# Four tiles per weight slice in every opening projection, with raw keys and queries copied out of PSUM

## The edit

All four opening tiles follow each weight slice in all four projections. ScalarE copies the raw keys and queries of these tiles out of PSUM into buffers that are idle then (`outt` slots 4 and 5, `xf` slots 2 and 3, and `sT` for query tile 0), so that a bank is free after the copy; squares and scaling read the copies. TensorE begins with 20 products on zeros, written into `pS`, and the turns of x tiles 2 and 3 come at slices 2 and 3. Behind the opening, tile 4's projections come in the order values, feed-forward, keys, queries. GpSimd clips the first four feed-forward tiles; the bias load moves to the GpSimd queue behind wfT, the loads of x tiles 4 and 5 wait for key and query slices, and Wo is issued right behind Wq. Every engine's order is changed to match.

```diff
@@ -73,15 +73,14 @@
     add(("x", 3), 7, "x_turned", 4)
     for t in range(LEAD):
         first("v", "v_ev", t)
-    for t in range(2):
+    for t in range(LEAD):
         first("y", "y_ev", t)
     add(("b", 0), 7, "z_done", 1)
-    for t in range(2, LEAD):
-        first("y", "y_ev", t)
     for t in range(LEAD):
-        first("k", "kh_done", t)
+        first("k", "k_raw", t)
     for t in range(LEAD):
-        first("q", "qh_done", t)
+        first("q", "q_raw", t)
+
     def score(t):
         for i in range(4):
             turn(("s", t, i), "masked", 4 * t + i + 1)
@@ -94,12 +93,12 @@
         todo = attended(t, ntl)
         turn(("b", t), "z_done", t - LEAD + 2)
         if t == LEAD:
+            pair("v", "v_ev", t)
+            pair("y", "y_ev", t)
+            score(0)
             pair("k", "kh_done", t)
+            context(0)
             pair("q", "qh_done", t)
-            score(0)
-            pair("v", "v_ev", t)
-            context(0)
-            pair("y", "y_ev", t)
             pair("w", "w_add", 0)
         elif len(todo) == 2:
             score(todo[0])
...
@@ -244,10 +245,19 @@
     rq_done = new_sem("rq_done")
     spad_ev = new_sem("spad_ev")
     frees = {n: new_sem(n) for n in ("x_turned", "z_done", "kh_done", "qh_done", "v_ev", "y_ev", "w_add",
-                                      "masked", "ctx_ev")}
+                                      "masked", "ctx_ev", "k_raw", "q_raw")}
     def slot(buf, t, n, c0=0, c1=D):
         return buf[:, (t % n) * D + c0:(t % n) * D + c1]
+
+    def raw(kind, t, c0, c1):
+
+
+        if kind == "q" and t == 0:
+            return sT[:, 2 * c0:2 * c1].bitcast(F32)
+        if t < 2:
+            return slot(outt, LEAD + t, OS, c0, c1)
+        return slot(xf, t, XS, c0, c1)
     def turns(t, n, first=0):
@@ -283,11 +293,10 @@
                                    ident[:, :])
             ins.then_inc(bank_full, 1)
-        def slices(kind, W, tiles, there=None):
-
-            for di in range(NT):
-                if there is not None:
-                    there(di)
+        def slices(kind, W, tiles, d0, d1, there):
+
+            for di in range(d0, d1):
+                there(di)
                 for t in tiles:
                     for j in range(2):
                         key = (kind, t, j)
@@ -301,9 +310,12 @@
                         if di == NT - 1:
                             ins.then_inc(bank_full, 1)
+        def busy(n):
+
+            for _ in range(n):
+                pe.matmul(pS[:, :], sT[:, 0:128], sT[:, 0:512], start=True, stop=True)
+
         def value_slice(di):
-            if di >= 4 and di - 2 < LEAD:
-                turn_x(di - 2)
             pe.wait_ge(wv_landed[di], 16)
         def ffn_slice(di):
@@ -410,39 +422,42 @@
                                     start=False, stop=True, skip_group_check=True)
             ins.then_inc(state_full, 1)
+        pe.wait_ge(zeros_done, 1)
+        busy(20)
         pe.wait_ge(ident_done, 1)
         turn_x(0)
+        busy(2)
         turn_x(1)
-        slices("v", Wv, (0, 1), value_slice)
-        for t in range(2, LEAD):
-            xnT_ready(t)
-            project("v", Wv, t, 0)
-            project("v", Wv, t, 1)
-        slices("y", Wf, (0, 1), ffn_slice)
+        busy(3)
+        slices("v", Wv, (0, 1), 0, 2, value_slice)
+        turn_x(2)
+        slices("v", Wv, (0, 1), 2, 3, value_slice)
+        turn_x(3)
+        slices("v", Wv, (2,), 0, 3, value_slice)
+        slices("v", Wv, (3,), 0, 3, value_slice)
+        slices("v", Wv, (0, 1, 2, 3), 3, 8, value_slice)
+        slices("y", Wf, (0, 1), 0, 3, ffn_slice)
+        slices("y", Wf, (2, 3), 0, 3, ffn_slice)
+        slices("y", Wf, (0, 1, 2, 3), 3, 8, ffn_slice)
+        slices("k", Wk, (0, 1), 0, 4, key_slice)
         first_betas()
-        for t in range(2, LEAD):
-            project("y", Wf, t, 0)
-            project("y", Wf, t, 1)
-        slices("k", Wk, (0,), key_slice)
-        for t in range(1, LEAD):
-            project("k", Wk, t, 0)
-            project("k", Wk, t, 1)
-        slices("q", Wq, (0,), query_slice)
-        for t in range(1, LEAD):
-            project("q", Wq, t, 0)
-            project("q", Wq, t, 1)
+        slices("k", Wk, (2, 3), 0, 4, key_slice)
+        slices("k", Wk, (0, 1, 2, 3), 4, 8, key_slice)
+        slices("q", Wq, (0, 1), 0, 4, query_slice)
+        slices("q", Wq, (2, 3), 0, 4, query_slice)
+        slices("q", Wq, (0, 1, 2, 3), 4, 8, query_slice)
         t = LEAD
         beta_logits(t)
+        project("v", Wv, t, 0)
+        project("v", Wv, t, 1)
+        project("y", Wf, t, 0)
+        project("y", Wf, t, 1)
+        scores(0)
         project("k", Wk, t, 0)
         project("k", Wk, t, 1)
+        context(0)
         project("q", Wq, t, 0)
         project("q", Wq, t, 1)
-        scores(0)
-        project("v", Wv, t, 0)
-        project("v", Wv, t, 1)
-        context(0)
-        project("y", Wf, t, 0)
-        project("y", Wf, t, 1)
         mix(0)
         for t in range(LEAD + 1, LEAD + 4):
             a, b = attended(t, NTL)
@@ -525,6 +540,21 @@
                 act.wait_ge(sum_done, n - 1)
             act.activation(sq[:, (n % 2) * 512:(n % 2 + 1) * 512], bank(key), AF.Square).then_inc(sq_done, 1)
+        def keep(kind, t):
+            if kind == "q" and t > 0:
+                act.wait_ge(frees["kh_done"], 2 * t + 2)
+            for j in range(2):
+                act.wait_ge(bank_full, fill[(kind, t, j)] + 1)
+                act.copy(raw(kind, t, j * 512, j * 512 + 512), bank((kind, t, j))).then_inc(frees[kind + "_raw"], 1)
+
+        def square_kept(kind, t, n):
+            for j in range(2):
+                act.wait_ge(frees[kind + "_raw"], 2 * t + j + 1)
+                if n + j >= 2:
+                    act.wait_ge(sum_done, n + j - 1)
+                act.activation(sq[:, j * 512:(j + 1) * 512], raw(kind, t, j * 512, j * 512 + 512),
+                               AF.Square).then_inc(sq_done, 1)
+
         def rk_of(t):
             c = slice((t % 2) * H, (t % 2 + 1) * H)
             act.wait_ge(guard_k, t + 1)
@@ -569,33 +599,48 @@
         rstd_of(LEAD)
         normalise(LEAD)
         beta_of(0, 0, LEAD * H)
+        keep("k", 0)
+        keep("k", 1)
+        square_kept("k", 0, 0)
+        keep("k", 2)
+        keep("k", 3)
+        square_kept("k", 1, 2)
+        rk_of(0)
+        square_kept("k", 2, 4)
+        rk_of(1)
+        square_kept("k", 3, 6)
+        rk_of(2)
         rstd_of(LEAD + 1)
+        rk_of(3)
+        n = 2 * LEAD
+        keep("q", 0)
+        square_kept("q", 0, n)
+        keep("q", 1)
+        square_kept("q", 1, n + 2)
+        rq_of(0)
+        keep("q", 2)
+        keep("q", 3)
+        rq_of(1)
         normalise(LEAD + 1)
-        n = 0
-        for t in range(LEAD):
-            square(("k", t, 0), n)
-            square(("k", t, 1), n + 1)
-            n += 2
-            rk_of(t)
-        for t in range(LEAD):
-            square(("q", t, 0), n)
-            square(("q", t, 1), n + 1)
-            n += 2
-            rq_of(t)
         t = LEAD
+        v_evac(t, 0)
+        v_evac(t, 1)
+        square_kept("q", 2, n + 4)
+        rq_of(2)
+        square_kept("q", 3, n + 6)
+        rq_of(3)
+        n += 2 * LEAD
         beta_of(t, (t % LEAD) * H, (t % LEAD + 1) * H)
         square(("k", t, 0), n)
         square(("k", t, 1), n + 1)
         rk_of(t)
+        ctx_evac(0, 0)
+        ctx_evac(0, 1)
+        spad_evac(0)
         square(("q", t, 0), n + 2)
         square(("q", t, 1), n + 3)
         n += 4
         rq_of(t)
-        v_evac(t, 0)
-        v_evac(t, 1)
-        ctx_evac(0, 0)
-        ctx_evac(0, 1)
-        spad_evac(0)
         rstd_of(t + 2)
         normalise(t + 2)
         for t in range(LEAD + 1, LEAD + 4):
@@ -693,8 +738,11 @@
         def scaled(dst, key, by, name):
             c0 = (key[1] % 2) * H + key[2] * 8
-            src = bank(key).rearrange("p (a c) -> p a c", c=DH)
-            v.tensor_tensor(dst.rearrange("p (a c) -> p a c", c=DH), src,
+            if key[1] < LEAD:
+                src = raw(key[0], key[1], key[2] * 512, key[2] * 512 + 512)
+            else:
+                src = bank(key)
+            v.tensor_tensor(dst.rearrange("p (a c) -> p a c", c=DH), src.rearrange("p (a c) -> p a c", c=DH),
                             by[:, c0:c0 + 8].unsqueeze(2).broadcast_to([128, 8, DH]),
                             ALU.mult).then_inc(frees[name], 1)
@@ -725,6 +773,8 @@
             for i in range(4):
                 key = ("s", t, i)
                 v.wait_ge(bank_full, fill[key] + 1)
+                if t == 0 and i == 0:
+                    v.wait_ge(frees["qh_done"], 2)
                 if i == 0 and t > 0:
                     v.wait_ge(bank_full, fill[("c", t - 1, 1)] + 1)
                 v.tensor_tensor(sT[:, i * 512:(i + 1) * 512].rearrange("p (a c) -> p a c", c=TL),
@@ -735,6 +785,10 @@
         def ffn(t, j):
             key = ("y", t, j)
```

(108 more changed lines are left out.)

## What the kernel has to compute

```python
xn = _layernorm(x)
q, k = _l2norm((xn @ Wq).reshape(B, L, 16, 64)), _l2norm((xn @ Wk).reshape(B, L, 16, 64))
v = (xn @ Wv).reshape(B, L, 16, 64)
beta = sigmoid(xn @ Wb + bb)
scores = einsum('blhd,bthd->bhlt', q, k) * beta * tril
attn = einsum('bhlt,bthe->blhe', scores, v).reshape(B, L, D) @ Wo
ffn = clip((xn @ (2 * (weights >= 0) - 1).T) * scale + bias, -100, 100)
return x + attn + ffn        # x: 16 x 2048 x 1024, float32
```

## Baseline

| what | before |
|---|---|
| time, median of 3 runs | 663.45 us (663.43 to 663.82) |
| profiled execution | 664.7 us, span of its slowest core 663.1 us |
| spans of the 8 cores | 659.5 to 663.1 us |
| granted TensorE clock, by core | 0.987 to 0.994 |
| TensorE (PE) busy | 630.6 us, 95% |
| VectorE (DVE) busy | 436.5 us, 66% |
| ScalarE (ACT) busy | 255.7 us, 39% |
| GpSimd (POOL) busy | 50.9 us, 8% |
| chain that ended last | PE 82%, DMA 7%, DVE 5%, issue 2%, ACT 2%, POOL 1% |

### Its profile

One profiled execution on the slowest core, in us unless ns is written; L12 is line 12 of the kernel. 1 busy time (PEld: TensorE's weight loads), 2 busy tenths in 40 slices (PEclk: granted clock), 3 DMA queues, 4 the chain that ended last, 5 costly groups with the idle time before them and its releaser, 6 DMA issues.

```text
span 663.1 us, 14385 instructions; the slowest of 8 cores (659.5 to 663.1 us)
## 1 busy us (share of the span) xinstructions
PE 630.6 (95%) x4832; PEld 304.6 (46%) x4832; DVE 436.5 (66%) x820; ACT 255.7 (39%) x599; POOL 50.9 (8%) x78
## 2 busy tenths in 40 slices
PE   2769979999999999999999999999999999999996
PEld 1324434444444444444444444444444444444443
DVE  4258777667666766666677667667666666766565
ACT  2303433433334344443333444343444433344330
POOL 5060020001010000000000000000000000000000
PEclk9879998999999999999999999999999999999999
DMA  8999999574575665655655765666557566544434
GB/s 186 209 268 175 118 147 175 125 185 103 130 174 112 118 124 120 134 128 128 113 115 116 129 136 128 128 112 118 129 117 133 128 109 132 114 110 99 109 81 112
DMA packets 117382, 88.26 MB, mean 133 GB/s; under 512 B 99648, under 2 KB 99648, under 8 KB 117312
## 3 DMA queue, kind: packets, MB, share of 16 engines
q1 hardware_dynamic: 106800, 58.22, 39.4%
q0 software_dynamic: 10512, 29.14, 26.4%
HBM read 55.12 MB, written 16.78 MB: 108 GB/s over the span
## 4 chain that ended last, share of the span: by engine, by line
PE 82%; DMA 7%; DVE 5%; issue 2%; ACT 2%; POOL 1%; ACTq 0%; DVEq 0%; SPq 0%; POOLq 0%
PE pB L339 57%; PE pB L352 16%; DMA outt<-wfT 6%; PE pB L400 3%; PE pB L367 3%; PE pB L389 2%; DVE ssq L684 1%; PE pS L409 1%; DVE ssk L684 1%; DVE qh L697 1%; PE pB L331 1%; POOL Wv L893 1%; ACT sq L526 1%; DVE outt L741 1%; DMA qT<-qh 0%
## 5 line engine op out<-in xcount | busy, mean ns | idle before, releaser
L352 PE MATMUL pB<-Wo,ctxT 128*128 128x512 bf16 x512 | 115.7, 379 | 1.3 <-ACT ctxT L548 1.1
L339 PE MATMUL pB<-Wq,xnT 128*128 128x512 bf16 x488 | 114.8, 380 | 0.0
L339 PE MATMUL pB<-Wk,xnT 128*128 128x512 bf16 x488 | 110.3, 380 | 0.0
L339 PE MATMUL pB<-Wv,xnT 128*128 128x512 bf16 x472 | 108.2, 382 | 0.6 <-DVE qh L697 0.4
L339 PE MATMUL pB<-Wf,xnT 128*128 128x512 bf16 x472 | 106.7, 379 | 0.0
L526 ACT ACTIVATE sq<-pB 128x512 f32<-128x512 f32 x126 | 74.5, 597 | 69.6 <-PE pB L339 66.6
L730 DVE TENSOR_TENSOR sT<-pB,mask 128x512 bf16<-128x512 f32 x128 | 79.3, 682 | 0.8 <-PE pB L367 0.3
L352 PEld LDWEIGHTS pB<-Wo,ctxT 128*128 128x128 bf16 x512 | 49.8, 98 | 61.4 <-issue 1.9
L339 PEld LDWEIGHTS pB<-Wv,xnT 128*128 128x128 bf16 x472 | 46.2, 98 | 57.8 <-issue 3.3
L684 DVE TENSOR_REDUCE ssq<-sq 128x8 f32<-128x512 f32 x64 | 43.4, 684 | 43.3 <-ACT sq L526 42.9
L339 PEld LDWEIGHTS pB<-Wf,xnT 128*128 128x128 bf16 x472 | 45.7, 98 | 54.6
(11 more groups left out here) (83 smaller groups left out, 448.8 us busy)
## 6 DMA issues: line engine op xcount, KB each, us to landing
xf<-x SPq DMA_DIRECT2D x32, 512.0 KB, 5.1
outt<-x POOLq DMA_DIRECT2D x31, 512.0 KB, 7.1
out<-outt SPq DMA_DIRECT2D x31, 512.0 KB, 2.9
outt<-wfT POOLq DMA_DIRECT2D x8, 512.0 KB, 28.0
Wv<-wv POOLq DMA_DIRECT2D x8, 256.0 KB, 15.5
Wk<-wk POOLq DMA_DIRECT2D x8, 256.0 KB, 18.1
Wq<-wq POOLq DMA_DIRECT2D x8, 256.0 KB, 27.2
Wo<-wo POOLq DMA_DIRECT2D x8, 256.0 KB, 10.2
```

The lines of the kernel that those rows point to most:

```text
L339: ins = pe.matmul(b, slot(xnT, t, XTS, di * 128, di * 128 + 128), W[:, di * D + j * 512:di * D + j * 512 + 512], start=(di == 0), stop=(di ...
L352: ins = pe.matmul(b, slot(ctxT, t, CS, c * 128, c * 128 + 128), Wo[:, p * D + j * 512:p * D + j * 512 + 512], start=(c == 0), stop=(c == P ...
```

## Measured

New time over old: 1.0129, so slower.

The changed kernel took 671.65 us (median of 4 runs, 668.03 to 677.48) beside 663.63 us for the kernel before (4 runs, 663.43 to 664.58): a ratio of 1.0129, 95% interval 1.0093 to 1.0165. It is slower, by 1.3%. In some runs the cores of one die show a lower granted clock and the time is longer; ratios and intervals leave such runs out.

A forecast was written before the change was run, and what follows sets the result against it. Ahead of the main loop, feed-forward weight, TensorE's projections, then VectorE's head norms bound it. Queries 7.1 us sooner (2 us more gained, 2 lost), a longer VectorE chain leaving 4.4 us: 659.0 us, between 654.0 and 664.5.

The forecast's parts named there:

- The feed-forward part: Opening feed-forward products: with all four tiles on every slice they end near 52.7 us instead of 59.8 us, 7.1 us sooner.
- two x loads no longer compete with the weight: Feed-forward weight's arrival in the opening: 2 us more gained, estimated, from the x loads moved out of its way.
- The step that failed: End of the first tiles' queries on TensorE: near 80.4 us instead of 87.5 us.
- the beta products were to wait for feed-forward sums: Opening, TensorE: beta products wait until all eight feed-forward sums have left their banks, losing 2 us again.
- The chain behind the queries: Queries' end to second scores: VectorE's work becomes the path, some 23 us, plus some 5 us for first copy, square and ScalarE's answers.
- the 108.4 us forecast: Start of the second scores: near 108.4 us instead of 112.8 us, a gain of 4.4 us that should last to the end.
- The slower way that was named: Opening: TensorE idles before late slices, then 40 products go slowly, losing 6.4 us; about 665.5 us; slower given 0.16.
- run 40: No run label but a verb: TensorE executes 40 late opening products slowly, 0.16 us more each, 6.4 us lost.

## Looking back

### Why the prediction was wrong

The forecast was 659.0 us, faster than the 663.5 us before; measured were 671.65 us.

The main cause is the order of loads that the change gave to SyncE's queue. Putting the 8 KB beta bias back to the front and issuing x tile 5 right behind x tile 4, with all else as changed, brought 671.65 down to 661.88 us. Neither alone did: with the bias alone the kernel took 670.87 us, with tile 5 alone 669.31 us. The two waits stand one behind the other on the way to the second scores, the products of `qT` and `kT` right ahead of tile 5's keys. Without the wait for the bias the one for tile 5 grew from 2.0 to 8.2 us; without the one for tile 5 TensorE still stood 6.7 us for the bias.

**The feed-forward part: right in kind, sized too low.** The prediction said that with four tiles on every slice the feed-forward products end near 52.7 us instead of 59.8 us, and 2 us sooner still because two x loads no longer compete with the weight, so at 50.7 us. They ended at 45.9 us, without a wait for a slice. With bias and x tiles 4 and 5 put back to their old places the last slice was signed at 47.2 us, against 42.2 us deferred (by the median of the cores 44.9 against 41.6 us), so the deferral gave 3 to 5 us and not 2. What brought the slice from 51.0 to 47.2 us (47.6 to 44.9 us by the median) with these loads in their old places no run shows.

**The step that failed: the opening queries, which ended at 87.5 us and were to end near 80.4 us.** They ended at 85.7 us, although the products ahead of them had ended 4.8 us sooner than forecast. From the end of the feed-forward products TensorE needed 39.9 us; the forecast had 27.7 us of products and 2 us that the beta products were to wait for feed-forward sums; TensorE's only wait for these sums was 0.3 us. 7.7 us of what was added are one wait: the keys of the fourth tile go into the bank that held the beta products, VectorE frees it by adding the beta bias, and the bias landed at 58.7 us, because its load had been put behind a wait for the fourth key slice. Another 2.5 us went after the wait: from 59.24 to 64.31 us TensorE issued 12 products in 5.07 us at a granted clock of 0.50, where 12 at 0.216 us take 2.6 us. The prediction counted the deferral of loads only as bandwidth for the weight and put the wait for what is deferred at nothing, without a reason. The diff showed it: the bias load stands unchanged in the text, and a new wait was put above it.

**A second wait that was not foreseen.** x tile 5 was issued at 65.3 us, held on the queue by the turn of tile 4, and landed 18.8 us later. Its statistics stand ahead of the first query copy in ScalarE's order, and TensorE's first product of tile 4 needs the bank that this copy frees. In the changed kernel that made a stop of 2.0 us, and the 16 value products behind it took 5.30 us instead of 3.61 us. It is why an early bias alone gained almost nothing: TensorE stood 8.2 us there instead.

**The chain behind the queries: right in size, in part by luck.** 28 us were forecast from the end of the queries to the second scores, instead of 25.3 us before, 23 us of them VectorE's work. Measured were 28.4 us in the changed kernel, with VectorE busy for 23.2 us of them, and 28.3 us with both loads early. But each of these two stretches holds the 1.7 us by which the 16 value products were slow, which the sum did not have; with bias and x tiles 4 and 5 at their old places, where these products took 3.61 us, the stretch took 26.6 us. (With tile 5 alone early it took 28.1 us with those products at 3.61 us, but there the 16 products of the output mix were slow, 5.13 us.) So the 28 us most likely hold some 1.7 us of lost clock. What the sum also lacked is the stop inside the second scores: their second half waits another 1.8 us for tile 4's scaled queries. With both loads early the second scores began at 107.4 us, even ahead of the 108.4 us forecast, but tile 5's keys behind them at 110.3 us, only 3.0 us sooner than the 113.3 us before; the time gained 2.3 us (661.88 against 664.18 us of the same comparison) where 4.4 us were forecast.

**The slower way that was named did not happen in the changed kernel.** It had TensorE stand idle ahead of the late feed-forward slices and then run 40 products slowly; the slices came early and those products ran without a wait. The same loss came later, behind the wait for the bias. With bias and x tiles 4 and 5 at their old places it did show, at a smaller size: TensorE waited 4.0 us for slices, and then 12 products took 5.0 us.

**Left open.** The trace is of a run of 668.03 us and accounts for 3.3 us against the profiled run of before, not for the whole 8 us of the medians. The other three runs took 671.3 to 677.5 us; in the longest the slowest core spanned 675.7 us at a mean granted clock of 0.949, and without that run the median is still 671.33 us. The runs with both loads early lie within 1.2 us, those with the bias alone within 1.7 us and those with tile 5 alone within 2.6 us, so the spread may go with the waits; that, and the step by which it arises, no trace shows.

### What to carry to other kernels

When a load is put behind a wait, list everything that is issued behind it on the same queue and ask for each who waits for it: here the deferral was for two x tiles, and the 8 KB load behind them held TensorE for 7.7 us. A loss with two waits in line is tested in a two-by-two, each alone and both, since the repair of one alone can show almost nothing: here 0.8 and 2.3 us, against 9.8 us for both. And where four tiles go through a stage together, an operation on one of them that an engine's fixed order puts in front holds the banks of all.

### What the runs showed of the hardware

A small load is not a quick one. The 8 KB bias took 10.2 us to land and the 512 KB of x tile 5 took 18.8 us, while GpSimd's queue was bringing weights. In the kernel before, the bias took 14.1 us from its issue at 3.3 us, and TensorE did not wait for it: what the change took away was the time in hand. The Trainium skill, "DMA: Bandwidth & Descriptors", section "Issuing engines are not separate DMA queues", says that DMAs issued from different engines share the same DMA engines. The stretches of the changed kernel are in line with it (us, busy time of PE, PEld, DVE, ACT and POOL, then TensorE's granted clock, the DMA engines' share, GB/s):

```profile
40.00:50.00 10.00, 9.58 (x48) 4.17 (x46) 6.26 (x10) 0.00 (x0) 10.00 (x17) 1.00 1.07 177
50.00:60.00 10.00, 2.28 (x38) 1.26 (x36) 1.13 (x3) 0.00 (x0) 0.92 (x1) 0.71 1.05 191
60.00:70.00 10.00, 10.00 (x38) 4.09 (x37) 0.74 (x3) 2.39 (x6) 0.00 (x0) 0.78 1.07 172
```

The DMA engines' share is full throughout (1.05 to 1.07); how much sooner the bias would have landed on idle engines no run here shows. The rows also show the price of a stop beyond its length: TensorE stood 7.7 us, the granted clock fell to 0.71 in that stretch, between its levels of 2.4 GHz (1.00) and 1.2 GHz (0.50), and stayed below full in the next, while TensorE was busy again. The same came after the 8.2 us stop with the bias alone early: 16 value products took 5.73 us, against 3.61 us in the run with tile 5 alone early, where TensorE had stood 1.2 us. Even the stop of 2.0 us ahead of tile 4 in the changed kernel was followed by 5.30 us for the same 16 products.
